# Expert sums by transposition, a bias in rounded passes, and picks summed on another engine

### What does this kernel compute?

```python
t = _unfold3x3(x)                                   # 4 x 3136 tokens
h = (t * sigmoid(relu(t @ W1 + b1) @ W2 + b2)) @ W3 + b3
h = concatenate([h, txt], axis=1)                   # 4 x 3213 x 64
# attention on layernorm(h)
q = l2_normalize(apply_rope(x @ W_Q)); k = l2_normalize(apply_rope(x @ WK.T)); v = x @ W_V.T
q_coef = einsum('tw,btc->bwc', W_h, q)              # 7 Haar rows over the sequence
k_coef = einsum('tw,btc->bwc', W_h, k)
attn = where(near_mask, q k / 8, W_h (q_coef k_coef / 8) W_h)   # causal, scaled, softmax
h = h + (softmax(attn) @ v) @ W_O.T
# experts on layernorm(h)
cw = top-2 of softmax(xf @ gate_w + gate_b)
out = sum over e of cw[:, e] * (gelu(xf @ W1[e] + b1[e]) @ W2[e] + b2[e])
h = h + out
```

### Which lines change?

`turn_out` turns by true transposes (`is_transpose`), which open the accumulation group. The bias follows in three passes of rounded parts (high x high, high x low, low x high); the parts are made by VectorE (`split_bias`, `low_shares`) and by eight more ScalarE copies. VectorE weighs eight jobs ahead of the remaining products, token copy and statistics, and picks come at other places between the weighings. For the first seven segments GpSimd sums the picked diagonal in halves (16, 8, 4, 2, 1), with two buffers; the last two stay on VectorE. The value sums run five tiles behind the rotary sums, where it was two. One product of the value segments comes ahead of the far pieces. Two of the four text stores at the end leave from ScalarE's queue.

```diff
+VALUES_LATE = 5
+PICK_LATE = 6
-        picked = work[:, 1984:2496]
+        picked = [work[:, 1984:2496], wts_f[:, 1344:1856]]
...
-            for j in range(NU + 2):
+            for j in range(NU + VALUES_LATE):
                 if j < NU:
                     rope_sums(j)
-                if j >= 2:
-                    value_sums(j - 2)
+                if j >= VALUES_LATE:
+                    value_sums(j - VALUES_LATE)
...
-            pe.wait_ge(s["b_seg"], NSEG)
+            pe.wait_ge(s["b_seg"], NSEG - 2)
+            pe.wait_ge(s["b_end"], 2)
...
+            pe.wait_ge(s["f_carry"], 1)
+            pe.matmul(ps[:, 4, 0:B * C], tab("rep", 40)[32:32 + NF], seg_v, start=True, stop=True).then_inc(s["f_ps"], 1)
+
             pe.wait_ge(s["f_sb"], 4)
...
-            pe.wait_ge(s["f_vsb"], 1)
-            pe.matmul(ps[:, 4, 0:B * C], tab("rep", 40)[32:32 + NF], seg_v, start=True, stop=True).then_inc(s["f_ps"], 1)
...
-                second_bias = b2_blk[r0:r1, :] if t == 2 * UT else b2_last
-                pe.matmul(ps[0:TP, 6, 0:t * C], cw_t[r0:r1, m // 2 * TP:(m // 2 + 1) * TP], second_bias, start=True, stop=False)
                 for n in range(t // 2):
-                    mm = pe.matmul(ps[0:TP, 6, n * 128:(n + 1) * 128], y_t[m % 2][:, n * TP:(n + 1) * TP], ident,
-                                   start=False, stop=(n == t // 2 - 1))
+                    pe.matmul(ps[0:TP, 6, n * 128:(n + 1) * 128], y_t[m % 2][:, n * TP:(n + 1) * TP], ident,
+                              is_transpose=True, start=(n == 0), stop=False)
+                pe.wait_ge(s["e_bias"], 2)
+                pe.wait_ge(s["e_lo"], 1 + sum(m // 2 >= g[0] for g in CWB[1:]))
+                at = slice(m // 2 * TP, (m // 2 + 1) * TP)
+                hi, lo = (b2_hi[r0:r1, :], b2_lo[r0:r1, :]) if t == 2 * UT else (last_hi, last_lo)
+                for n, (w, bias_part) in enumerate(((cw_hi, hi), (cw_hi, lo), (cw_lo, hi))):
+                    mm = pe.matmul(ps[0:TP, 6, 0:t * C], w[r0:r1, at], bias_part, start=False, stop=(n == 2))
                 mm.then_inc(s["e_turn"], 1)
...
-                    ins = act.activation(cw_t[0:w, g * TP:(g + 1) * TP], ps[0:w, 7 if n else 2, i * TP:(i + 1) * TP], ACT.Copy)
+                    turned_w = ps[0:w, 7 if n else 2, i * TP:(i + 1) * TP]
+                    act.activation(cw_t[0:w, g * TP:(g + 1) * TP], turned_w, ACT.Copy)
+                    ins = act.activation(cw_hi[0:w, g * TP:(g + 1) * TP], turned_w, ACT.Copy)
...
+            for g in range(NSEG - 2):
+                pool.wait_ge(s["b_pick"], g + 1)
+                held = grid(picked[g % 2], 32)
+                for n, w in enumerate((16, 8, 4, 2)):
+                    pool.tensor_tensor(held[:, :, 0:w], held[:, :, 0:w], held[:, :, w:2 * w], ALU.add).then_inc(s["b_half"], 1)
+                    pool.wait_ge(s["b_half"], 4 * g + n + 1)
+                pool.tensor_tensor(seg_e[:, g * 16:(g + 1) * 16], held[:, :, 0], held[:, :, 1], ALU.add).then_inc(s["b_seg"], 1)
...
-                if g >= 1:
-                    dve.wait_ge(s["b_seg"], g)
+                if g >= 2:
+                    dve.wait_ge(s["b_seg"], g - 1)
...
-            weigh_qk(0)
-            weigh_qk(1)
+            for n in range(8):
+                weigh_qk(n)
             products(ROUND_AT[PAIRS - 1, 4])
-            weigh_qk(2)
-            weigh_qk(3)
+            tokens_out(PAIRS - 1)
+            weigh_qk(8)
+            weigh_qk(9)
+            products(JOBS - 2)
+            pick_segment(0)
+            weigh_qk(10)
+            weigh_qk(11)
+            products(JOBS - 1)
+            weigh_qk(12)
+            weigh_qk(13)
+            pick_segment(1)
             stats_of(PAIRS - 2)
-            products(JOBS - 2)
-            weigh_qk(4)
-            products(JOBS - 1)
-            weigh_qk(5)
-            tokens_out(PAIRS - 1)
+            weigh_qk(14)
             stats_of(PAIRS - 1)
             value_variances(1)
-            weigh_qk(6)
-            weigh_qk(7)
-            done = 8
+            for n in range(15, 18):
+                weigh_qk(n)
+            pick_segment(2)
             value_norms(1)
             norms(1)
...
+            def split_bias():
+                dve.wait_ge(s["d_ffn2"], 112)
+                dve.tensor_copy(b2_hi, b2_blk).then_inc(s["e_bhi"], 1)
...
+                dve.tensor_tensor(b2_lo, b2_blk, b2_hi.bitcast(F32), ALU.subtract).then_inc(s["e_bias"], 1)
...
+            split_bias()
+            low_shares(0)
             biased(*GROUPS[2])
```

More of the change, by code:

```diff
@@ L396, in build @@
         x_lo = [stack[:, xs0 + (2 + i) * UN:xs0 + (3 + i) * UN] for i in range(2)]
+        hl0 = xs0 + 4 * UN
+        cw_hi, cw_lo = (stack[:, hl0 + i * CWG * TP:hl0 + (i + 1) * CWG * TP] for i in range(2))
+        hl1 = hl0 + 2 * CWG * TP
+        b2_hi, b2_lo = (stack[:, hl1 + i * 512:hl1 + (i + 1) * 512] for i in range(2))
+        last_hi, last_lo = (stack[0:32, hl1 + 1024 + i * 256:hl1 + 1280 + i * 256] for i in range(2))
+        assert hl1 + 1536 <= 13312
         ew2_sb = vx[:, 11648:11648 + 512]
@@ L426, in build @@
         ln1 ln1_root ln2 ln2_root ln_bn
-        b_tps b_t b_ps b_sb b_sq b_free b_v b_qk b_dots b_root b_chain b_w b_r b_pick b_seg b_vs
+        b_tps b_t b_ps b_sb b_sq b_free b_v b_qk b_dots b_root b_chain b_w b_r b_pick b_half b_seg b_end b_vs
         f_ps f_sb f_dve f_far f_carry f_vhi f_vsb f_exp f_pow f_dhi f_dw f_known f_u
@@ L430, in build @@
         g_zero g_wps g_w g_xn g_tps g_t g_ps g_logit g_dve g_exp g_cw g_cwps g_cwt g_lo
-        e_hi e_x e_h e_g e_gm e_w e_yt e_turn e_out""".split()
+        e_bhi e_bias e_lo e_hi e_x e_h e_g e_gm e_w e_yt e_turn e_out""".split()
         s = {n: sem(n) for n in names}
@@ L591, in _ @@
             sp.wait_ge(s["e_out"], NM)
-            for b in range(B):
+            for b in range(2):
                 k = B * TI + b
@@ L1165, in _ @@
             act.wait_ge(s["b_free"], JOBS + 1)
-            for j in range(6):
+            for j in range(8):
                 scale_values(j)
             norm_root(1)
+            for j in range(8, 12):
+                scale_values(j)
             value_root(1)
-            for j in range(6, NU):
+            for j in range(12, NU):
                 scale_values(j)
@@ L1274, in _ @@
             turn_in(NM - 1)
+            act.wait_ge(s["e_out"], NM)
+            for b in range(2, B):
+                k = B * TI + b
+                act.dma_start(out[b, HW * HW:SEQ, :], h[0:TXT, k * C:(k + 1) * C]).then_inc(s["d_out"], 16)
         @block.gpsimd
@@ L1493, in pick_segment @@
                 dve.wait_ge(s["b_r"], max(j for j, q in SPANS if q == g) + 1)
-                if g >= 1:
-                    dve.wait_ge(s["b_seg"], g)
-                dve.tensor_tensor(grid(picked[0:rows], 32), grid(ps[0:rows, 1 - g % 2, :], 32),
+                if g >= 2:
+                    dve.wait_ge(s["b_seg"], g - 1)
+                mine = picked[g % 2][0:rows]
+                dve.tensor_tensor(grid(mine, 32), grid(ps[0:rows, 1 - g % 2, :], 32),
                                   tab("diag", rows).unsqueeze(1).to_broadcast([rows, 16, 32]), ALU.mult)\
@@ L1498, in pick_segment @@
                    .then_inc(s["b_pick"], 1)
-                dve.wait_ge(s["b_pick"], g + 1)
-                dve.tensor_reduce(seg_e[0:rows, g * 16:(g + 1) * 16], grid(picked[0:rows], 32), AX.X, ALU.add)\
-                   .then_inc(s["b_seg"], 1)
+                if g >= NSEG - 2:
+                    dve.wait_ge(s["b_pick"], g + 1)
+                    dve.tensor_reduce(seg_e[0:rows, g * 16:(g + 1) * 16], grid(mine, 32), AX.X, ALU.add)\
+                       .then_inc(s["b_end"], 1)
             value_norms(0)
@@ L1504, in _ @@
             norms(0)
-            weigh_qk(0)
-            weigh_qk(1)
+            for n in range(8):
+                weigh_qk(n)
             products(ROUND_AT[PAIRS - 1, 4])
-            weigh_qk(2)
-            weigh_qk(3)
-            stats_of(PAIRS - 2)
-            products(JOBS - 2)
-            weigh_qk(4)
-            products(JOBS - 1)
-            weigh_qk(5)
-            tokens_out(PAIRS - 1)
+            tokens_out(PAIRS - 1)
+            dve.memset(seg_e[C:128, 16 * NF:16 * NSEG], 0.0).then_inc(s["g_zero"], 1)
@@ L1516, in _ @@
+            weigh_qk(8)
+            weigh_qk(9)
+            products(JOBS - 2)
+            dve.wait_ge(s["d_table"], 16)
+            pick_segment(0)
+            weigh_qk(10)
+            weigh_qk(11)
+            products(JOBS - 1)
+            dve.memset(gw_c, 0.0).then_inc(s["g_zero"], 1)
+            weigh_qk(12)
+            weigh_qk(13)
+            pick_segment(1)
+            stats_of(PAIRS - 2)
+            weigh_qk(14)
             stats_of(PAIRS - 1)
             value_variances(1)
-            weigh_qk(6)
@@ L1519, in _ @@
-            weigh_qk(7)
-            done = 8
+            for n in range(15, 18):
+                weigh_qk(n)
+            pick_segment(2)
             value_norms(1)
```

(23 more changed lines are left out.)

### What did one profiled run look like?

The page is one execution under the profiler, slowest core; times in us unless marked ns, Lnnn a source line. Parts: engine busy times, 40 slices in busy tenths (PEclk is TensorE's granted clock), DMA queues, the critical chain, the costliest instruction groups (busy, mean ns, idle before and its releaser), DMA issues.

```text
span 628.0 us, 9429 instructions
## 1 busy us (share of the span) xinstructions
PE 555.8 (89%) x3319; PEld 308.9 (49%) x3319; DVE 459.3 (73%) x1144; ACT 340.5 (54%) x762; POOL 38.6 (6%) x63
## 2 busy tenths in 40 slices
PE   5999999999999776787079948889999999999997
PEld 2455555555555442235056548845455455455454
DVE  2667776678888899665859957778887776777763
ACT  1544544467877858902133323266666656666663
POOL 0000000000000000000069800000000000000000
PEclk9999999999999986797569955579999999999999
DMA  8333422222220011000010001437777777777752
GB/s 225 94 96 112 144 69 70 68 70 70 70 69 2 1 25 63 1 0 5 0 35 1 2 1 49 190 128 263 276 276 285 261 265 264 278 279 283 269 197 79
DMA packets 30594, 77.46 MB, mean 123 GB/s; under 512 B 18371, under 2 KB 22272, under 8 KB 26816
## 3 DMA queue, kind: packets, MB, share of 16 engines
q1 hardware_dynamic: 29075, 75.45, 34.5%
q10 hardware_dynamic: 1472, 1.41, 0.9%
HBM read 73.12 MB, written 3.74 MB: 122 GB/s over the span
## 4 chain that ended last, share of the span: by engine, by line
PE 71%; DVE 16%; POOL 5%; ACT 3%; issue 2%; DMA 1%; POOLq 0%; SPq 0%; DVEq 0%; ACTq 0%
PE ps L984 15%; PE ps L973 13%; PE ps L660 9%; PE ps L705 8%; PE ps L694 6%; POOL work L1290 3%; PE ps L998 2%; PE ps L858 2%; PE ps L996 2%; POOL work L1287 2%; PE ps L734 2%; PE ps L951 2%; DVE stack_f L1488 1%; PE ps L942 1%; DVE nrm L1385 1%
## 5 line engine op out<-in xcount | busy, mean ns | idle before, releaser
L1825 DVE TENSOR_TENSOR vx<-vx 128x448 f32<-128x448 f32 (+1 forms) x240 | 131.5, 605 | 53.1 <-ACT vx L1241 53.1
L1241 ACT ACTIVATE vx<-ps,bias 128x448 f32<-128x448 f32 (+1 forms) x240 | 129.6, 622 | 72.6 <-PE ps L973 72.6
L984 PE MATMUL ps<-vx 128*64 128x448 f32 (+1 forms) x480 | 102.2, 547 | 0.1
L1049 ACT ACTIVATE work<-ps,bias 128x448 f32<-128x448 f32 x140 | 78.1, 637 | 38.6 <-PE ps L694 38.6
L1358 DVE TENSOR_TENSOR work<-work,vx 128x448 f32<-128x448 f32 x140 | 79.8, 614 | 18.6 <-ACT work L1049 18.6
L973 PE MATMUL ps<-stack,wts 64*128 64x448 f32 (+1 forms) x720 | 89.8, 382 | 1.9 <-ACT vx L1241 1.9
L973 PEld LDWEIGHTS ps<-stack,wts 64*128 64x128 f32 x720 | 63.1, 189 | 38.9 <-ACT vx L1241 21.8
L660 PE MATMUL ps<-vx,wts_f 128*64 128x448 f32 x280 | 60.3, 567 | 6.1 <-DMA vx<-in_pair_dram 6.1
L705 PE MATMUL ps<-work,w_sb 128*64 128x448 f32 x280 | 60.0, 559 | 0.0
L984 PEld LDWEIGHTS ps<-vx 128*64 128x64 f32 x480 | 29.2, 137 | 45.8 <-issue 43.6
L694 PE MATMUL ps<-vxr,workr 64*128 64x448 f32 x210 | 46.8, 392 | 0.0
(11 more groups left out here) (230 smaller groups left out, 798.9 us busy)
## 6 DMA issues: line engine op xcount, KB each, us to landing
vx<-cw_rows SPq DMA_DIRECT2D x28, 1792.0 KB, 6.5
vx<-in_pair_dram SPq DMA_DIRECT2D x27, 291.0 KB, 3.4
vx<-in_pair_dram SPq DMA_DIRECT2D x54, 116.0 KB, 3.5
out_dram<-h SPq DMA_DIRECT2D x28, 112.0 KB
vx<-cw_rows SPq DMA_DIRECT2D x2, 896.0 KB, 4.3
work<-in_table_dram SPq DMA_DIRECT2D x1, 1780.0 KB, 8.1
work<-in_table_dram SPq DMA_DIRECT2D x1, 839.0 KB, 4.4
cw_rows<-stack_f SPq DMA_DIRECT2D x7, 56.0 KB, 1.6
```

The costliest lines, as they stand in the source:

```text
L984: mm = pe.matmul(ps[side * C:(side + 1) * C, 4 + m % 2, 0:units_of(m) * TU], ew2_sb[:, e * C:(e + 1) * C], act_of(m, e, side), start=(e == ...
L1049: act.activation(gates[2 * k + side], ps[:, 1 + g % 2 * 2 + side, 0:UN], ACT.Sigmoid, bias=b2_sb[:, k:k + 1]).then_inc(s["s_sig"], 1)
L1241: act.activation(act_of(m, e, side), ps[:, e % 2 * 2 + side, 0:units_of(m) * TU], ACT.Gelu, bias=eb1_sb[:, e:e + 1])\
L1825: dve.tensor_tensor(g3d, g3d, shares[:, :, side, e % 4], ALU.mult).then_inc(s["e_gm"], 1)
```

### How fast was the old version?

| | |
|---|---|
| median of 3 runs | 626.9 us (625.83 to 628.63) |
| profiled execution | 629.76 us, span 628.0 us |
| TensorE busy | 555.8 us, 89% |
| VectorE busy | 459.3 us, 73% |
| ScalarE busy | 340.5 us, 54% |
| GpSimd busy | 38.6 us, 6% |
| from 450 to 600 us: TensorE / VectorE / ScalarE busy | 150.0 / 112.5 / 98.7 us |
| chain that ended last, TensorE's share | 71% |

### What happened to the run time?

Faster: a run takes 2.7% less time than it did.

The changed kernel takes 609.24 us (median of 4 runs, 608.17 to 610.44), against 627.54 us: 18.3 us less, ratio 0.9728 with a 95% interval of 0.9687 to 0.9769. The profiled execution took 608.17 us, span 606.4 us.

The account below looks back on a forecast made before the run. TensorE, never idle from about 411 us, was taken to bound the expert stage, and VectorE to set the pace between 235 and 285 us. Sum: 626.9 - 9.4 - 8 - 1.2 + 1 = 609.3, so 609 us, range 600 to 618.

Parts of the forecast that it names:

- the new turn: End of each expert round: true transposes and rounded bias passes save 0.65 us per round, 9.4 us over 14.5 rounds.
- the stretch ahead of the attention: Between 235 and 285 us, TensorE waits 13.2 us ahead of the rotary sums; 8 us were counted as gain.
- The extra work of ScalarE and VectorE: Expert stage: eight extra copies and extra subtractions fall into free time, except perhaps 1 us at two rounds.
- the 4.8 us of sums taken off VectorE: Between 235 and 285 us: seven pick sums of 0.69 us each leave VectorE, which sets the pace.
- the feared slower outcome: Picks and TensorE's banks wait for GpSimd's additions, 2 us for each of seven; gelus limit experts; near 631 us; slower 0.03.
- the 1.2 us forecast: The earlier product for the value segments and the shorter last turn together give about 1.2 us.

### Why the time came out as forecast, and which terms were off

The forecast was 609 us from 600 to 618, and 609.24 us was measured, down from 627.54. The direction was right, and so was the larger cause. Two terms were mis-sized in opposite ways: the new turn brought about 2.5 us more than forecast, the stretch ahead of the attention 1.6 us less. In the two traces all stretches together differ by 21.6 us where 17.6 had been added up, and the medians differ by 18.3, so that the number fits within 0.3 us is luck.

**The main cause is the new turn at the end of each expert round.** In the kernel before, TensorE is busy for 150.0 of the 150 us from 450 to 600 us, and a turn cost it 2.10 us per round: 1.04 us for the float32 bias and 1.06 us for four float32 products with the identity. The turn takes 1.25 us after the change, and the round fell from 14.42 to 13.58 us. With the new turn alone in the old kernel the time was 612.82 us beside 625.23, and the expert stage was 201.48 us long where it had been 213.44: 12.0 us, two thirds of the gain.

**The size of that term was too small.** The prediction counted 0.65 us per round, 9.4 us in all; it was 0.84 us. Four transposes took 0.58 us where 0.64 had been taken from the token stage. The bias took 0.67 us where 0.8 had been reckoned from pairs of up products in the same format. The step that failed was to price the bias by its format alone and not by its place. With the bias as one float32 product, but behind the transposes, it cost 0.84 us instead of 1.04 and the round took 13.77 us. So about 0.17 us of each round come with the new place, next to up products with which the chain shows it mixed, and only about 0.19 us from the rounding. The rounded passes were not run in the old place, and what it is about the new place that saves time stays open.

**The extra work of ScalarE and VectorE cost nothing.** The prediction set aside 1 us for the rounds where the eight extra copies and the subtractions come together. The round with the last four of those copies shortened like all others (14.95 to 14.10 us, where turning the weights adds its own half microsecond in both kernels), and TensorE's wait for ScalarE's gelus stayed at 1.9 us in all. Even after the change VectorE was busy for only 117.4 and ScalarE for 104.8 of the 150 us from 450 to 600 us.

**The stretch ahead of the attention gave less: 6.4 us where 8 were forecast** (from the first weighing to the end of the centring of the expert weights, 53.14 to 46.76 us). The prediction held that VectorE sets the pace there, that weighing eight jobs at once lets TensorE start on more tiles early, and that TensorE's own backlog comes next. The chain of waits bears this out. Before, it passed back and forth between VectorE and TensorE (L858 the rotary sums) until 277.82 us:

```profile
277.08 0.70 DVE stack_f L1488
...
277.82 0.42 PE ps L858
```

After, it stays with VectorE until 261.76 us, and then TensorE works off 17.9 us of rotary and value sums and the centring (L881 comes behind it) without a wait on the chain:

```profile
261.15 0.61 DVE wts_f L1525
...
261.80 1.81 PE ps L866 x4
...
279.72 0.14 PE ps L881 x2
```

The step that was mis-sized is the 4.8 us of sums taken off VectorE. Put back on VectorE, with all else as changed, they lengthened the stretch only to 47.60 us, the chain passed to TensorE alone at 262.06 us, and the time was 608.0 us beside 625.23, the same ratio as the changed kernel's. TensorE's wait for VectorE ahead of the rotary sums, from which the 8 us were estimated, fell from 13.2 to 8.6 us; it was no measure of the stretch, since with the sums back it was 11.0 us. In single traces the new orders of VectorE's and ScalarE's work were worth 2.5 to 4.3 us, the moved sums 0.8 us in the new orders and 2.6 in the old, and the longer lag of the value sums 1.0 to 1.3 us. They shorten the same stretch, so the separate gains must not be added. Which part pays most stays open: two kernels with the same code up to the end of the stretch took 46.76 and 48.87 us for it, and the kernel with both old orders put back, 609.99 us beside 629.81, was by its ratio no slower than the changed one.

**Part of the moved sums was paid back.** While GpSimd added, VectorE's weighings slowed from 684 to 751 ns on average, 28 x 67 ns = 1.9 us of the 4.8 us that had been taken off it; with the sums back on VectorE a weighing took 684 ns again. With the old orders, GpSimd's sums and a lag of two it took 811 ns: 3.6 us back. This was no part of the prediction. GpSimd needed 2 to 3 us for the halvings of a pick, but the picks' waits name only TensorE, so the feared slower outcome, picks that wait for GpSimd, did not come.

**Small terms.** From the centring to the attention's first product with the values, where the product of the value segments now comes ahead of the far pieces, the trace took 32.50 us before and with the new turn alone, and 31.84 us after: 0.7 us. The shorter last turn brought 0.3 us (1.32 to 0.98 us). Together they are close to the 1.2 us forecast. The attention was 1.0 us shorter in the trace, with no change in it; the same code took 47.05 us in the changed kernel and 47.75 us in the one with the float32 bias, so that is not a gain that can be claimed.

### What carries over to other kernels?

Where TensorE is never idle, price every instruction by how far the chain advances over it, not by the mean length of its record, and ask of a small product what runs next to it: the bias gained about as much here with its new place as with its new format. A float32 product with the identity whose only task is to turn a tile is worth replacing by a true transpose, even inside an accumulation group that other passes finish. When several changes fill the same wait, expect less than their sum, and before moving work to GpSimd look at which of VectorE's instructions will run beside it.

### What did the runs show of the hardware that was not expected?

GpSimd and VectorE slow each other. The timeline after, both engines, around GpSimd's first pick (L1525 the picks, L1516 the weighings, L1306 GpSimd's halvings, L1308 its last addition):

```profile
242.62 0.68 DVE L1525 TENSOR_TENSOR work<-ps,work 128x512 f32<-128x512 f32 x1
243.22 1.82 DVE L1516 TENSOR_TENSOR stack_f<-stack_f,stat 112x512 f32<-112x512 f32 x2
243.45 2.67 POOL L1306 TENSOR_TENSOR work<-work 128x256 f32<-128x256 f32 x4 [242.41 <-DVE work L1525]
...
247.22 0.68 DVE L1516 TENSOR_TENSOR stack_f<-stack_f,stat 112x512 f32<-112x512 f32 x1
```

Two weighings beside GpSimd's additions take 1.82 us; two undisturbed ones took 1.29 us before. VectorE's and GpSimd's rows around the fifth pick, and behind them GpSimd's last addition for the sixth:

```profile
263.01 1.85 POOL L1306 TENSOR_TENSOR wts_f<-wts_f 128x128 f32<-128x128 f32 x3
263.41 0.94 DVE L1516 TENSOR_TENSOR stack_f<-stack_f,stat 112x512 f32<-112x512 f32 x1
264.28 0.68 DVE L1525 TENSOR_TENSOR work<-ps,work 128x512 f32<-128x512 f32 x1
264.88 2.43 DVE L1516 TENSOR_TENSOR stack_f<-stack_f,stat 112x512 f32<-112x512 f32 x3
264.94 0.69 POOL L1308 TENSOR_TENSOR work<-wts_f 128x16 f32<-128x16 f32 x1
...
271.00 0.22 POOL L1308 TENSOR_TENSOR work<-wts_f 128x16 f32<-128x16 f32 x1
```

GpSimd's last addition takes 0.69 us beside weighings and 0.22 us while VectorE waits. The picks, which read one operand from PSUM, keep their 684 ns on average, and the one at 264.28 us keeps it beside GpSimd; the weighings are back at 0.68 us once GpSimd is idle. The Trainium skill, "SBUF — State Buffer", section "Who interferes with whom", says that a VectorE instruction with both inputs in SBUF contends with a GpSimd instruction that reads SBUF, and that one with at most one SBUF input, outside the two-port modes, does not. These rows agree: a weighing rose from 684 to 751 ns on average, a pick stayed at 684 ns.

Of transposes the Trainium skill, "TensorE: Matmul & The Clock Gate", section "Part 4: PE-mode transpose", names about 275 ns for a bf16 tile of 128x128 in a kernel. The record here, a float32 tile of 128x112, agrees with 273 ns, but back to back each cost 0.145 us, and that is the number for a sum.

With shorter rounds a possible next limit shows. The waits after, 420 to 600 us (engine and line, what it waited for, us in total, times, longest us; L1257 the gelus, L1883 VectorE's weighing of the experts, L981 the up products):

```profile
ACT vx L1257 <- PE ps L981: 55.0, 53, 2.4
...
DVE vx L1883 <- ACT vx L1257: 31.8, 47, 1.6
...
DVE vx L1883 <- DMA vx<-cw_rows: 4.3, 3, 1.7
```

VectorE now waits three times for the broadcast shares, which it never did before by the same view. TensorE hardly felt it: it was busy for 179.97 of those 180 us.
